# Attention over eight cores: transposes of probabilities placed directly behind the scores in each slot

### What does this kernel compute?

```python
h = relu(layernorm(x))                       # x: (16, 512, 512)
q, k, v = (split_heads(h @ W.T) for W in (Wq, Wk, Wv))
a = einsum('bhnd,bhmd->bhnm', q, k) * D**-0.5 + 2 * adj[:, None]
p = softmax(a)                               # rows that are all zero give 0
o = einsum('bhnm,bhmd->bhnd', p, v)
out = x + merge_heads(o) @ Wo.T
```

### What was edited?

Within TensorE's loop over slots, the call that transposes the probabilities of unit slot - LAG stands directly behind the scores, ahead of the projections. The waits inside the functions, the constants and the other engines' programs are the same.

```diff
             for slot in range(FIRST_SLOT, SLOTS + CU + PER):
                 if 0 <= slot + AHEAD < SLOTS:
                     make_scores(slot + AHEAD)
+                if 0 <= slot - LAG < SLOTS:
+                    transpose_probs(slot - LAG)
                 for (s, c), both in QK_PLAN.items():
                     for which, slots in zip("qk", both):
                         if share(slots, slot):
...
                     for c in range(CHUNKS):
                         if by_chunk[c] == slot:
                             o_rows(1, tile, range(3 * c, 3 * c + 3))
-                if 0 <= slot - LAG < SLOTS:
-                    transpose_probs(slot - LAG)
                 for i in finish_at(slot, SPREAD_AT):
                     spread_r(i)
                 for i in parts_at(weighs, slot, WEIGH_AT):
```

### What did one profiled run look like?

One profiled execution on the slowest core, in us unless ns is written; L12 is line 12 of the kernel. 1 busy time (PEld: TensorE's weight loads), 2 busy tenths in 40 slices (PEclk: granted clock), 3 DMA queues, 4 the chain that ended last, 5 costly groups with the idle time before them and its releaser, 6 DMA issues.

```text
span 233.9 us, 4944 instructions; the slowest of 8 cores (231.1 to 233.9 us)
## 1 busy us (share of the span) xinstructions
PE 225.3 (96%) x1674; PEld 178.2 (76%) x1674; DVE 156.6 (67%) x412; ACT 165.6 (71%) x384; POOL 64.5 (28%) x70
## 2 busy tenths in 40 slices
PE   7699999979999999999999999999999999999995
PEld 7498888848787778778787878787878787778784
DVE  3833036978868945877686857686676379979453
ACT  2446337898879975767796787776579777979640
POOL 3443806187153012201500360322131320112000
PEclk9769999999999999999999999999999999999999
DMA  5992888820730650000187027605700077300013
GB/s 142 220 383 62 205 221 299 204 68 0 180 92 1 143 129 1 4 0 0 41 192 223 1 59 184 208 1 120 197 28 21 16 175 223 127 3 3 3 48 135
DMA packets 13321, 25.49 MB, mean 109 GB/s; under 512 B 2160, under 2 KB 2416, under 8 KB 13040
## 3 DMA queue, kind: packets, MB, share of 16 engines
q1 hardware_dynamic: 13296, 25.17, 40.6%
HBM read 10.49 MB, written 2.10 MB: 54 GB/s over the span
## 4 chain that ended last, share of the span: by engine, by line
PE 86%; ACT 4%; DVE 4%; issue 2%; DMA 2%; POOL 0%; SPq 0%; DVEq 0%; ACTq 0%
PE proj_ps L404 24%; PE t_ps L516 22%; PE o_ps L545 13%; PE s_ps L508 12%; PE proj_ps L483 7%; PE s_ps L483 2%; DMA rows<-in_x 2%; PE s_ps L404 2%; ACT ring L783 2%; PE s_ps L422 2%; PE t_ps L526 1%; ACT pT L796 1%; DVE ring L634 1%; DVE stats L592 1%; PE t_ps L495 0%
## 5 line engine op out<-in xcount | busy, mean ns | idle before, releaser
L783 ACT ACTIVATE ring<-ring,neg_max 128x512 f32<-128x512 f32 x128 | 92.0, 720 | 22.5 <-DVE neg_max L634 22.3
L634 DVE CUSTOM_DVE_ANT_0 ring<-s_ps,adj_sb 128x512 f32<-128x512 f32 x128 | 85.2, 684 | 19.8 <-PE s_ps L508 18.7
L516 PE MATMUL t_ps<-ident,ring 128*128 128x128 f32 x512 | 76.8, 273 | 2.1 <-ACT pT L796 2.1
L516 PEld LDWEIGHTS t_ps<-ident,ring 128*128 128x128 f32 x512 | 62.7, 140 | 18.2 <-ACT ring L783 2.8
L647 DVE COPY pT<-t_ps 128x512 f32<-128x512 f32 x59 | 40.7, 690 | 30.9 <-PE t_ps L516 29.7
L508 PE MATMUL s_ps<-qk_stack 96*128 96x512 f32 x128 | 60.6, 477 | 0.0
L796 ACT ACTIVATE pT<-t_ps 128x512 f32<-128x512 f32 x69 | 40.3, 586 | 11.2 <-PE t_ps L516 11.2
L888 POOL TENSOR_TENSOR r_row<-r_small 128x512 f32<-128x512 f32 (+2 forms) x10 | 8.7, 872 | 76.2 <-DVE r_small L664 76.2
L508 PEld LDWEIGHTS s_ps<-qk_stack 96*128 96x128 f32 x128 | 24.2, 189 | 6.4 <-issue 4.5
L783 ACT ACTIVATION_READ_ACCUMULATOR ring<-ring,neg_max 128x1 f32 x128 | 24.5, 191 | 0.0
L545 PE MATMUL o_ps<-pT,rows 128*32 128x256 f32 (+1 forms) x288 | 15.7, 358 | 0.0
(11 more groups left out here) (104 smaller groups left out, 319.8 us busy)
## 6 DMA issues: line engine op xcount, KB each, us to landing
qk_stack<-qk_parts SPq DMA_DIRECT2D x96, 128.0 KB, 2.4
rows<-in_x SPq DMA_DIRECT2D x8, 256.0 KB, 5.5
adj_sb<-in_adj SPq DMA_DIRECT2D x8, 256.0 KB, 4.2
v_first<-in_x SPq DMA_DIRECT2D x8, 256.0 KB, 3.2
out<-v_first SPq DMA_DIRECT2D x7, 256.0 KB, 2.1
pT<-in_wv SPq DMA_DIRECT2D x1, 1024.0 KB, 10.5
pT<-in_wo SPq DMA_DIRECT2D x1, 1024.0 KB, 8.9
pT<-in_wq SPq DMA_DIRECT2D x1, 768.0 KB, 11.9
```

The source lines that it names most:

```text
L516: mm = nc.tensor.transpose(t_bank("p", g)[:, m * P:(m + 1) * P], ring[:, g % RING, m * P:(m + 1) * P], ident[:, :])
L634: nc.vector.tensor_tensor_reduce(ring[:, g % RING, :], s_ps[:, g % (AHEAD + 1), :], adj_sb[:, nt, :], -2.0, 3e38, ALU.add, ALU.min, neg_ma ...
L783: nc.scalar.activation(ring[:, g % RING, :], ring[:, g % RING, :], ACT.Exp, bias=neg_max[:, g % UNITS:g % UNITS + 1], scale=-1.0, accum_ou ...
```

### How fast was the old version?

| | |
|---|---|
| time, median of 3 runs | 236.35 us (236.29 to 236.5) |
| profiled execution, its own time | 235.69 us |
| its span, slowest core | 233.9 us (cores 231.1 to 233.9) |
| TensorE matmul busy | 225.3 us, 96% |
| TensorE weight load busy | 178.2 us, 76% |
| ScalarE busy | 165.6 us, 71% |
| VectorE busy | 156.6 us, 67% |
| GpSimd busy | 64.5 us, 28% |

### What did the forecast say?

The prediction took TensorE to bound the kernel where the change acts, busy 225.3 us of a 233.9 us span. It summed 236.35 + 0.23 (projection behind the long wait) + 0.05 (little slack) = 236.6 us, range 235.7 to 237.6 us.

### Faster or slower?

Slower: a run takes 2.2% more time than it did.

The changed kernel takes 242.2 us, and the kernel before 236.43 us beside it: a ratio of 1.0221, 95% interval 1.0179 to 1.0262. The 242.2 us is the median of four executions, one of which ran with four of its cores at a lower granted clock and took 272.8 us; the other three took 241.01 to 242.54 us, and the ratio goes by such undisturbed executions alone. So the changed kernel is slower beyond doubt; whether by more or less than 2% is open. The forecast was 236.6 us.

A forecast was written before the change was run, and what follows sets the result against it.

The forecast's parts named there:

- Where TensorE never waits, the order should cost nothing: In slots without TensorE waits, the same blocks in another order have about the same sum; earlier copies there are worth 0.
- slots that come to a copy with little slack: Slots where TensorE reaches the transposes with ScalarE's copy barely done: another 0.05 us added to the forecast.
- The long wait of 1.25 us: At 48.95 us transposes stay pinned by ScalarE's back-to-back chain; the projection matmul now comes behind the wait, adding 0.23 us.
- The three other waits: TensorE's remaining waits for ScalarE's copies of probabilities share 2.1 - 1.2 = 0.9 us; no separate cost in the sum.
- The way to the other side: Earlier transposes feed both copying engines early enough to halve the 2.1 us of waits: 235.3 us; faster by over 0.2%: 0.22.

### Why was the prediction wrong, and what the change costs?

**The main cause.** The kernel went from 236.4 to 242.2 us because, in seven of the slots through which TensorE's loop walks (one score matmul each), TensorE now comes to the transposes before ScalarE has copied the bank that they need, and the projections or transposes of h that used to run in that time stand behind the wait. TensorE's listed waits for ScalarE's copies rose from 2.1 to 7.2 us with busy time unchanged (225.3 and 224.6 us), and the seven slots grew by 5.7 us of the 5.8 us that was lost from the second score matmul to the last matmul (197.6 to 203.4 us). With eight slots back in the old order the kernel took 238.3 us, and 2.4 us of the 5.8 us remained; a cost of the new order in every slot would have left 241 us or more. The loss has two parts. Lost filling is about 4.1 us: where only the covering work moved, a slot lost the smaller of its time and the time by which the copy came too late, such as 0.77 us in a slot with three matmuls of 0.23 us each, and 0.49 us in one where the copy came 0.47 us too late. Feedback is about 1.6 us: ScalarE itself waits for the moved work, and its next copies come later. With the transposes of h alone put back ahead, the kernel took 239.4 us, and a slot in which nothing had been edited gave back 0.87 us; in that kernel slot 26 still kept 0.43 us from the k that ScalarE gets late, and slot 33 gave back 0.70 us, of which some 0.44 us was the block itself: 0.87 + 0.43 + 0.26 = 1.6 us. The split is an estimate. With ScalarE's reads of k and of h moved one slot later in both orders, the new order cost 3.3 us instead of 5.8 us in the same stretch; that took 2.5 us away, but the edit also lengthened the old order by 1.1 us.

**"Where TensorE never waits, the order should cost nothing": right as it stands, and the step that failed by how it was applied.** A slot of the same contents takes 1.37 us in either order, and 120 of 127 slots changed by less than 0.2 us. But the prediction took slots with no wait in the profile for slots with slack. In five of the seven slots the profile before lists no wait for the transposes, because projections ran until the copy was there. In two of them the copy ended only 0.15 us before the transposes started, in two 0.37 us and in one 1.1 us; what counted was whether it ended before the projections began, and it never did. In one of them (slot 114) the copy ended at 202.70 us, the transposes started at 202.84 us, and the new order wants them at 201.97 us. The 0.05 us put down for "slots that come to a copy with little slack", together with the three shorter listed waits, to which the sum gave nothing, was the term that failed: it measured 5.7 us, 4.1 us of it in the five slots without a listed wait.

**The long wait of 1.25 us would push one projection matmul, 0.23 us, behind it, with the transposes where they were: about the right size, but the transposes moved.** The matmul did come behind the wait, and there it took 0.32 us to the next score matmul (48.59 to 48.91 us); the wait was still 1.23 us. But reckoned from the second score, ScalarE's copy came 0.17 us sooner (14.95 us instead of 15.12 us), and the transposes came sooner with it, so ScalarE's chain ahead of it was not pinned, as the prediction took it to be. The slot itself took 2.35 us before and 2.33 us after, since the wait swallowed some 0.2 us that earlier slots had lost; at its end seven cores were 0.16 to 0.17 us behind the kernel before, and the eighth, whose copy didn't come sooner, 0.43 us.

**The three other waits, 0.9 us in all, were only counted, not looked at.** Two of them stood in slots 26 and 33, with 0.18 and 0.36 us left of a longer wait that the transposes of h covered. They became 1.05 and 1.06 us and cost 1.6 us together. The third, 0.33 us, had no work between scores and transposes that could move, and it stayed.

**The way to the other side, that earlier transposes feed the copying engines sooner and halve the waits: not so here.** One copy did come sooner, by 0.17 us, and with half of each exponential left out of both orders the long wait did fall from 1.04 to 0.60 us. But TensorE comes to the transposes sooner by all of the work that it used to do ahead of them, up to 1.63 us in one slot: the waits rose to 7.2 us.

**What was not foreseen at all** is the circle between the queues. ScalarE's program holds reads of h and k between its copies of probabilities. With TensorE waiting for a copy ahead of the transposes of h, ScalarE idled 1.25 us for h and TensorE then 1.75 us for the next copy. The Trainium skill, TensorE: Matmul & The Clock Gate, section Step-by-step: what each phase is for, says that only weight loads are pulled ahead and "The MATMULs themselves stay in program order". By that rule no projection passes transposes that wait, and the trace agrees: behind the transposes of 206.66 us, which had waited 0.72 us, the first projection matmul starts at 207.04 us.

**What the runs leave open.** With half of each exponential left out of both orders, the new order still cost 3.3 us (238.8 against 235.5 us), so a less busy ScalarE takes away less than half, and in the seven slots only 1.2 of 5.7 us. With eight slots put back to the old order the kernel still took 238.3 us: three other slots grew by 0.4 to 0.8 us, two of them two slots behind a mended one, where the same bank comes round. Their sizes fit the cover that these slots had in the kernel before (0.48, 0.52 and 0.66 us, against 0.44, 0.54 and 0.80 us measured), but that a loss in one slot spares the next ones is a reading of the traces, not shown by a run. A third bank for the transposes, which would take the wait itself away, was not tried.

### What carries over to other kernels?

Before a block that waits is moved ahead of one that doesn't, compare in every place the time at which the awaited work ends with the time at which the block would now come, not the list of waits: a wait that other work covers is listed nowhere, and here some 4.1 us of such cover was lost, and 1.6 us by feedback, where 2.1 us of waits were listed. Take the comparison as a list of suspects and not as a sum: in the trace of the kernel before (core 4) the copy came 0.4 us or more too late for the new place of the transposes in fourteen slots, 9.9 us in all. All seven slots that lost time are among them, but the other seven lost at most 0.15 us each, because each move also shifts the copies behind it. On an engine that executes in order, work that waits for nothing is worth most ahead of the wait, and above all when the engine waited for needs its result. Where such a loss is mended in single slots, look for it again in the slots that use the same buffer next; here 2.4 of 5.8 us came back elsewhere or stayed.

### What did the runs show of the hardware?

- The loop repeats very closely. From the second score to the last matmul seven of eight cores took 203.4 us within 0.1 us, while their whole spans differed by 1.8 us (237.3 to 239.1 us). A difference of 0.5 us can be read from this stretch in one trace; the times of the before kernel ranged over 3 us in the largest set.
- From the end of ScalarE's copy to the start of the transposes that it frees, 0.14 to 0.15 us pass (82.83 + 0.58 to 83.55 us, and 202.13 + 0.57 to 202.84 us).
- Half the columns do not halve an exponential: 256 columns took 0.50 us where 512 took 0.72 us.
- TensorE can wait up to 0.17 us without a listed idle time: the view ends a matmul 0.40 us after its start, and the next one can start after 0.23 us. A slot with three projection matmuls took 1.58 us instead of 1.37 us with no wait listed.
